# Macaron block with routed experts: four groups instead of two, 128-row expert blocks of both layers in one row, and the chains between the layers set between blocks

## The diff under test

The tokens are four groups of 8 tiles, and a block has 128 rows. As 4 groups x 2 layers x 23 blocks are 184 blocks, as many expert rows go through as before. All 184 blocks stand in one row on every engine, in unrolled code. The other work (statistics, splits, routes, reversals, convolution, combining, loads and stores) is cut into pieces, each with a place in units of blocks, and a `Side` issues the pieces between blocks. The row in DRAM carries, beside its parts and number, the token's probability; ScalarE applies it as it takes y out of PSUM, so that combining is two plain additions. The layer norm's output sums to zero over its channels, so channel 127 is left out of the product: its row of W1 is taken from the others, and b1 goes in its place, against a constant one in the transposed rows. The router's products are of float16 and bfloat16 parts instead of float32. The low product of W2 goes to the same place in PSUM as the others. A convolution channel takes 4 matmuls of up to 16 columns instead of 6, for each group. The Toeplitz matrices are loaded for each group anew, eight channels at a time.

```diff
-G = 2
+G = 4
 TG = NT // G
-BR = 2 * P
-NB = (TG * P * TOP_K - E) // BR + E
-ROW = 2 * D + 2
+NSB = (TG * P * TOP_K - E) // P + E
+ROW = D + 2
+NQ = LAYERS * G
+BLOCKS = NQ * NSB
+PAIRS = (NSB + 1) // 2
+XSR, XTR, HRING, YRING, YS, YG, XN = 6, 3, 3, 2, 6, 2, 4
+TO_ACT, TO_DVE, DVE_TO_ACT, ACT_TO_DVE = 2, 1.5, 1, 0.5
+WINDOW = 28
+START = NSB + 4
+MID = [conv_places(START + WINDOW * m, 2.5) for m in range(G)]
+ROUTE = [router_places(9 * q - 17) for q in range(G)] + \
+        [router_places(at["conv"] + CBLOCKS * at["conv_step"] + TO_DVE + 0.1) for at in MID]
+LAST = [{"comb": (G + m + 1) * NSB + 4} for m in range(G)]
...
+            def load_toeplitz(c):
+                b, slot = c % TCHUNKS, c % TRING
+                if c >= TRING:
+                    sp.wait_ge(s_cv, c - TRING + 1)
+                src = bass.AP(kern_d.tensor, 2, [[2, P], [2 * KPAD, P], [1, 2 * LENGTH]])
+                sp.dma_start(toep[:, slot * TC:(slot + 1) * TC, :], src[:, b * TC:(b + 1) * TC, :]).then_inc(s_toep[slot], 16)
...
+            def rows_side():
+                for q in range(1, NQ):
+                    for i in range(TOP_K * TG):
+                        yield ROUTE[q]["scatter"] + i * ROUTE[q]["scatter_step"]
+                        scatter_rows(q, i // TG, i % TG)
+
+            for i in range(TOP_K * TG):
+                scatter_rows(0, i // TG, i % TG)
+            side = Side(rows_side())
+            for n in range(BLOCKS):
+                scatter_outputs(n)
+                side.upto(n + 3)
...
+            def output(n):
+                np = pair_of(n)
+                act.wait_ge(s_y, n + 1)
+                if n >= YS:
+                    act.wait_ge(s_yst[n % YS], 16 * (n // YS))
+                weight = xs[:, np % XSR, n - first_block(np), D + 1:].bitcast(F32)
+                A.activation(ysb[:, n % YS, :], YB[n % YRING][:, 0:D], ACT.Copy, scale=weight).then_inc(s_ya, 1)
+            for n in range(BLOCKS):
+                relu(n)
+                if n >= 2:
+                    output(n - 2)
+                if loaded < NQ * PAIRS and first_block(loaded) <= n + 2:
+                    copy_rows(loaded)
+                    loaded += 1
+                side.upto(n)
...
+            for i in range(KEARLY):
+                kernel_sums(i)
+            side = Side(merged(statistics_side(), split_side(), route_side(), conv_side(), kernel_side(), results_side()))
+            side.upto(-0.1)
+            for n in range(BLOCKS):
+                expert_hidden(n)
+                side.upto(n)
...
+                for i, c in enumerate(channels):
+                    both = xhl[m][:, :, :, d].rearrange("p t s -> p s t")
+                    mm(bk[:, :, :, c], th0, both, True, False)
+                    mm(bk[:, :, 1::2, c], th1, xhl[m][:, 0::2, :, d].rearrange("p t s -> p s t"), False, False)
+                    mm(bk[:, 0, 1::2, c], tl1, xhl[m][:, 0::2, 0, d], False, False)
+                    last = mm(bk[:, 0, :, c], tl0, xhl[m][:, :, 0, d], False, True)
+            def hidden(n):
+                if j % RB == 0:
+                    pe.load(er, etab[0:1, q, j:j + RB])
+                e = pe.snap(er[j % RB], min_val=0, max_val=E - 1)
+                for k in range(HC):
+                    stationary(e, f"w1h{k}")
+                    stationary(e, f"w1l{k}")
+                for k in range(HC):
+                    o = b[:, k * P:(k + 1) * P]
+                    high, low = (w[k][:, bass.ds(e * P, P)] for w in (w1h, w1l))
+                    mm(o, high, xh, True, False)
+                    mm(o, high, xl, False, False)
+                    last = mm(o, low, xh, False, True)
+            def output(n):
+                weights = [w[k][:, bass.ds(e * P, D)] for k in range(HC) for w in (w2h, w2l)]
+                bias = b2w[0:96, bass.ds(e * D, D)]
+                for w in weights + [bias]:
+                    pe.lower_ap(w)
+                for k in range(HC):
+                    mm(o, hh[:, n % HRING, at], high, k == 0, False)
+                    mm(o, hl[:, n % HRING, at], high, False, False)
+                    mm(o, hh[:, n % HRING, at], low, False, False)
+                mm(o, selb[0:96, :], bias, False, True).then_inc(s_y, 1)
+            for n in range(BLOCKS):
+                if n + 2 < BLOCKS:
+                    hidden(n + 2)
+                if loaded < NQ * PAIRS and first_block(loaded) <= n + 4:
+                    transpose_rows(loaded)
+                    loaded += 1
+                output(n)
+                side.upto(n)
```

More of the change, by code:

```diff
@@ L28 @@
 CB = 32
[L29 to L55, removed]
@@ L58, in block_steps @@
[L58 to L78, removed]
@@ L81, in first, with first_block @@
-def first(n, count):
-    return isinstance(n, int) and n < count
+CBLOCKS = D // CB
+TC = 8
+TCHUNKS = D // TC
+TRING = 7
+XSR, XTR, HRING, YRING, YS, YG, XN = 6, 3, 3, 2, 6, 2, 4
+RB = 16
+KCH = 4
+KCHUNKS = N_STATE // KCH
+KEARLY = 6
+CH = P - 1
+NORMS = [("router", q) for q in range(G)] + [n for m in range(G) for n in (("conv", m), ("router", G + m))]
+ROUTER_NORM = [NORMS.index(("router", q)) for q in range(NQ)]
+CONV_NORM = [NORMS.index(("conv", m)) for m in range(G)]
+def first_block(np):
+    return np // PAIRS * NSB + 2 * (np % PAIRS)
@@ new lines, in blocks_of, with pair_of, __init__, upto @@
+def blocks_of(np):
+    return range(first_block(np), first_block(np) + (2 if 2 * (np % PAIRS) + 1 < NSB else 1))
+def pair_of(n):
+    return n // NSB * PAIRS + n % NSB // 2
+class Side:
+    def __init__(self, pieces):
+        self.pieces = pieces
+        self.at = next(pieces, None)
+    def upto(self, block):
+        while self.at is not None and self.at <= block:
+            self.at = next(self.pieces, None)
+    def rest(self):
+        self.upto(10 ** 6)
+def merged(*sides):
+    waiting = [[at, i, s] for i, s in enumerate(sides) for at in [next(s, None)] if at is not None]
+    while waiting:
+        first = min(waiting, key=lambda w: (w[0], w[1]))
+        yield first[0]
+        first[0] = next(first[2], None)
+        if first[0] is None:
+            waiting.remove(first)
@@ new lines, with router_places @@
+TO_ACT, TO_DVE, DVE_TO_ACT, ACT_TO_DVE = 2, 1.5, 1, 0.5
+TWO_BY_TWO = [0, 0.5, TO_ACT + 0.2, TO_ACT + 0.7]
+def router_places(start):
+    at = {"stat": start, "xn": start + 1 + DVE_TO_ACT}
+    at["split"] = at["xn"] + ACT_TO_DVE
+    at["logit"] = at["split"] + 0.1
+    at["route"] = at["logit"] + 2 * (TO_ACT + 0.1) + TO_DVE
+    at["exp"] = at["route"] + DVE_TO_ACT
+    at["gap"] = at["exp"] + ACT_TO_DVE + 0.5
+    at["choice"] = at["gap"] + DVE_TO_ACT
+    at["prefix"] = at["route"] + 1.1
+    at["slots"] = at["prefix"] + TO_DVE
+    at["scatter"], at["scatter_step"] = at["slots"] + 3, 0.7
+    return at
@@ L171, in macaron_kernel @@
         ends = sb("ends", [P, E])
[L172 to L183, removed]
@@ L203, in macaron_kernel @@
[L203 to L211, removed]
@@ new lines, in load_rows @@
+            def load_rows(np):
+                q, p = divmod(np, PAIRS)
+                if p == 0:
+                    for s in s_sc:
+                        sp.wait_ge(s, 16 * (TG // 2) * (q + 1))
+                if np >= XSR:
+                    for n in blocks_of(np - XSR):
+                        sp.wait_ge(s_yst[n % YS], 16 * (n // YS + 1))
+                count = len(blocks_of(np))
+                rows = slot_x[q][2 * p * P:(2 * p + count) * P, :].rearrange("(a p) c -> p a c", p=P)
+                sp.dma_start(xs[:, np % XSR, 0:count, :], rows).then_inc(s_xs[np % XSR], 16)
@@ new lines, in load_outputs @@
+            def load_outputs(q, u):
+                n = q * QUADS + u
+                if n == 0:
+                    sp.wait_ge(s_kinvc, 1)
+                if n >= YG:
+                    sp.wait_ge(s_comb, n - YG + 1)
+                if u == 0:
+                    for r in range(YS):
+                        sp.wait_ge(s_yst[r], scatters_of(r, (q + 1) * NSB))
+                rows = pair_y[q][SLOTS:, :].rearrange("(k t p) c -> p k t c", k=TOP_K, p=P)
+                for k in range(TOP_K):
+                    sp.dma_start(yg[:, n % YG, k, :, :], rows[:, k, 4 * u:4 * u + 4, :]).then_inc(s_yg[n % YG], 16)
@@ new lines, in outputs_side, with stores_side, fills_side @@
+            def outputs_side():
+                for q in range(NQ):
+                    at = MID[q] if q < G else LAST[q - G]
+                    for u in range(QUADS):
+                        yield at["comb"] + u - 1
+                        load_outputs(q, u)
+            def stores_side():
+                for g in range(G):
+                    for u in range(QUADS):
+                        yield LAST[g]["comb"] + u + 2
+                        store_out(g, u)
+            def fills_side():
+                for q in range(2, NQ):
+                    yield 0.1 + (q - 2)
+                    fill(q)
@@ L385, in _ @@
-            sp.wait_ge(s_out, 16 * NT // 2)
+            load_x(1)
```

(207 more changed lines are left out.)

1322 lines of the change are left out of this document (511 added, 811 removed).

## The program it belongs to

```python
def ffn(x):                              # x is 16 x 256 x 128, eight experts, two are chosen per token
    gate = softmax(x @ Wg + bg)
    h = relu(einsum('btc,ech->bteh', x, W1) + b1)          # 128 -> 512
    y = einsum('bteh,ehc->btec', h, W2) + b2               # 512 -> 128
    score, idx = top_k(gate, 2)
    return sum(take_along_axis(y, idx) * softmax(score))
def conv(x):                             # causal convolution of each channel over 256 positions
    kernel = einsum('dn,dnk->dk', C * B_bar, exp(log_A_bar * k))   # 64 states
    return fft_convolve(x, kernel) + D * x
x = x + 0.5 * ffn(layernorm(x))          # layer 0
x = x + conv(layernorm(x))
x = x + 0.5 * ffn(layernorm(x))          # layer 1
```

## Where the time went without the edit

| | before |
|---|---|
| median of the runs | 604.45 us |
| profiled execution, its own time | 607.45 us |
| its span in the profile | 605.5 us |
| TensorE matmul busy | 425.9 us (70%), 4,974 matmuls |
| VectorE busy | 405.3 us (67%) |
| GpSimd busy | 340.4 us (56%) |
| ScalarE busy | 277.9 us (46%) |
| chain that ended last | GpSimd 32%, issue 28%, TensorE 17%, VectorE 15%, DMA 6% |

### Profiler output for the unedited kernel

The page is one execution under the profiler, slowest core; times in us unless marked ns, Lnnn a source line. Parts: engine busy times, 40 slices in busy tenths (PEclk is TensorE's granted clock), DMA queues, the critical chain, the costliest instruction groups (busy, mean ns, idle before and its releaser), DMA issues.

```text
span 605.5 us, 16175 instructions
## 1 busy us (share of the span) xinstructions
PE 425.9 (70%) x4974; PEld 356.9 (59%) x4975; DVE 405.3 (67%) x1230; ACT 277.9 (46%) x611; POOL 340.4 (56%) x396
## 2 busy tenths in 40 slices
PE   0512221999788988898885993308999879999950
PEld 0501221888666777777682992306888657888840
DVE  8788583599776678999499668703554444766636
ACT  1502440699774555554324603204655535566620
POOL 3006487677777686655100007775777776888650
PEclk9999999999989999999655555557999998999995
DMA  7996012232232799961450401113232323433417
GB/s 216 366 440 246 27 44 83 80 89 83 79 87 80 224 374 329 320 216 45 123 178 2 141 4 44 53 50 89 87 96 78 87 79 89 120 118 111 150 48 208
DMA packets 76338, 81.47 MB, mean 135 GB/s; under 512 B 9128, under 2 KB 67712, under 8 KB 75776
## 3 DMA queue, kind: packets, MB, share of 16 engines
q1 hardware_dynamic: 64048, 55.98, 30.1%
q0 software_dynamic: 11520, 24.73, 11.5%
q10 hardware_dynamic: 720, 0.11, 0.1%
HBM read 45.83 MB, written 34.96 MB: 133 GB/s over the span
## 4 chain that ended last, share of the span: by engine, by line
POOL 32%; issue 28%; PE 17%; DVE 15%; DMA 6%; SPq 1%; ACT 1%; POOLq 0%; DVEq 0%; ACTq 0%
POOL slot_x L465 19%; PE bank L1039 16%; POOL pair_y L476 12%; DVE hsplit L866 2%; DMA xs<-slot_x 2%; DVE xa L906 2%; DMA slot_x<-xrow,slots 2%; DMA pair_y<-ysb,rowid 1%; PE bank L1091 1%; DMA xs<-pair_y 1%; DVE st L690 1%; DVE ysb L873 1%; DVE toep L981 1%; DVE xm L950 1%; PE bank L1060 1%
## 5 line engine op out<-in xcount | busy, mean ns | idle before, releaser
L476 POOL DMA_INDIRECT pair_y<-ysb,rowid x184 | 178.4, 970 | 84.1 <-issue 49.2
L866 DVE SCALAR_TENSOR_TENSOR hsplit<-bank,hsplit 128x512 f16<-128x512 f32 x184 | 122.6, 688 | 64.5 <-ACT hsplit L579 61.3
L1039 PE MATMUL bank<-xt,w1p 128*128 128x256 f16 x1104 | 153.8, 277 | 0.0
L1039 PE MATMUL bank<-w2p,hsplit 128*128 x1472 | 138.7, 248 | 19.2 <-DVE hsplit L866 17.5
L465 POOL DMA_INDIRECT slot_x<-xrow,slots x128 | 128.0, 1000 | 40.2 <-issue 34.4
L1039 PEld LDWEIGHTS bank<-w2p,hsplit 128*128 128x128 f16 x1472 | 115.8, 99 | 35.4 <-issue 26.1
L1039 PEld LDWEIGHTS bank<-xt,w1p 128*128 x1104 | 109.4, 99 | 31.2 <-issue 1.9
L579 ACT ACTIVATE hsplit<-bank 128x512 f16<-128x512 f32 x184 | 107.8, 597 | 39.1 <-PE bank L1039 37.3
L588 ACT ACTIVATE ysb<-bank 128x256 f32<-128x256 f32 x92 | 35.4, 384 | 97.8 <-PE bank L1039 79.3
L572 ACT ACTIVATE xt<-bank 128x512 f16<-128x512 f16 x92 | 54.4, 595 | 41.8 <-PE bank L1091 41.1
L1039 PE MATMUL bank<-sel,b1rows 128*128 x184 | 71.5, 388 | 1.3 <-ACT xt L572 1.3
(11 more groups left out here) (152 smaller groups left out, 445.1 us busy)
## 6 DMA issues: line engine op xcount, KB each, us to landing
toep<-kern_d SPq DMA_DIRECT2D x16, 896.0 KB
slot_x<-toep SPq DMA_DIRECT2D x4, 2967.0 KB, 20.9
xs<-slot_x SPq DMA_DIRECT2D x92, 129.0 KB
yg<-pair_y POOLq DMA_DIRECT2D x32, 128.0 KB
toep<-kern_d SPq DMA_DIRECT2D x2, 2048.0 KB, 8.6
pair_y<-ysb,rowid POOLq DMA_INDIRECT x184, 2.2
xa<-in_L_attn_x_dram SPq DMA_DIRECT2D x4, 512.0 KB, 7.2
toep<-in_L_ffn_W_dram SPq DMA_DIRECT2D x1, 2048.0 KB, 13.2
```

The source lines that it names most:

```text
L476: pool.indirect_dma_start(out=pair_y[layer][g], out_offset=bass.IndirectOffsetOnAxis(ap=row, axis=0), in_=ysb[:, n % YS_RING, a, :], in_of ...
L866: V.scalar_tensor_tensor(hl[:, v % 2, half], HB[2 * (v % 2) + j][:, :], 0.0, hh[:, v % 2, half], ALU.max, ALU.subtract).then_inc(s_hl, 1)
L1039: return nc.tensor.matmul(o, lhsT=a, rhs=b, start=start, stop=stop)
```

## Expected

The prediction took TensorE, just over GpSimd, to bound the row of blocks. Head 75 us, blocks 410 us and tail 12 us summed to 497 us, between 466 and 550, with chance 0.95 of being faster.

## Measured

Slower: a run takes 20.5% more time than it did.

The changed kernel takes 728.56 us (four runs, 728.08 to 729.72) against 604.58 us before (604.02 to 605.43): the ratio is 1.2052, with a 95% interval of 1.2031 to 1.2073. The profiled execution took 729.72 us, with a span of 728.0 us. Of the kernels of the experiments, the one with small Toeplitz loads and the one with both edits had one execution each that ran longer at a lower granted clock, and it is left out of their numbers.

The account below looks back on a forecast made before the run.

Parts of the forecast that it names:

- The bound of a block: All 184 blocks: TensorE, at 2.27 us a block, binds just over GpSimd at 2.03 us; VectorE and ScalarE stay below.
- TensorE's own part: Expert matmuls of one 128-row block: 1.48 us by columns, at most 2.7 us with weight loads, estimated 1.8 us.
- The prediction's way to a slower end: TensorE's queue can't keep up in unrolled code: 3.0 us a block, 639 us in all; slower had chance 0.04.
- An average over the row: GpSimd beside the 184 blocks: 296 scatters left, at 1.26 us each, make 373 us, 2.03 us a block.
- The head: Before the first block: x, weights, route, 16 scatters of 1.26 us, early kernel sums; about 75 us instead of 105.
- The tail: At the end: one scatter, one load, two additions and a store of a smaller group; about 12 us instead of 25.
- the prediction's terms for the blocks: TensorE over all blocks: 331 us expert work, 62 us convolution, about 25 us router, 418 us; the sum used 410.
- The gap between the layers: Between the layers, as from 350 to 365 us, TensorE ran no expert block; the middle's chains now go between blocks.

Follow-up runs that it names:

- both edits: Changed kernel with the Toeplitz loads after the first seven at an eighth of their size and a single load of expert-number registers: 629.0 us, ratio 1.0373.

## Looking back

### Why the prediction missed

**The outcome and its main cause.** The prediction said 497 us (466 to 550), faster; measured were 728.6 us against 604.6 us, a ratio of 1.205. The main cause of the loss is two new kinds of stop for TensorE between the blocks, and they were shown by taking them away: the Toeplitz matrices are loaded again for every group, 64 MB instead of 18 MB, and TensorE loads its expert numbers 16 registers at a time. With the later Toeplitz loads at an eighth of their size the kernel took 673.5 us; with a single load of registers, 702.3 us; with both, 629.0 us. These kernels leave out most of the later matrices, or the choice of experts after the first 16 blocks, and do the same number of matmuls. So 99.6 us of the 124 us by which the change is slower hang on these two, and the kernel without them is still 3.7% slower than the one before. The other 132 us to the predicted 497 us are misses of several terms, below; of these only a few microseconds were tested.

**The bound of a block.** The prediction took TensorE for 2.27 us a block and GpSimd for 2.03 us, on average over 184 blocks, and let the larger one, TensorE, set the time of the whole row. That step failed: TensorE does not bind. In the changed kernel a block takes 3.3 us, with TensorE busy for 61% of the span. The bound was looked for among the busy times of the engines, and neither the DMA queue nor the register loads were in the sum. TensorE's own part was smaller than predicted, not larger: at full clock its short matmuls come every 56 ns, 50 of them in 2.80 us, so that a block costs it about 1.6 us where the prediction has 1.8 us.

**The Toeplitz loads.** Missing from the sum, though the diff states them: 64 loads of 1 MB where there were 16 of 0.9 MB and two of 2 MB. In the stretches where they run, the DMA engines are full, and a load of expert rows (130 KB, on the same queue behind them) lands after 9.5 us instead of 2.3 us and takes 2.93 us to issue instead of 0.36 us. The records of the DMA engines give a mean of 51 ns for each piece of 1 KB there; 1,024 pieces on 16 engines are 3.3 us for a load and 209 us for 64. The Trainium skill, page "DMA: Bandwidth & Descriptors", section "Queues, rings and completion order", says that a hardware queue has one ring on each of the 16 DMA engines and that descriptors are consumed in ring order. The late landings of this trace (9.5 us) agree with it. Whether rows would be late by as much if the matrices came through another queue was not tried. What is shown is that the bytes of the 57 later loads cost 55 us.

**The register loads.** The prediction's way to a slower end was TensorE's queue, which couldn't keep up with 27 matmuls, 27 loads and 17 computed addresses. That isn't what happened: in the last group matmuls follow each other at 56 ns through whole blocks, and with the late rows and the register loads removed a block took 1.72 us there. What did stop it is one instruction, not their number: a load of 16 registers took 3.8 to 4.1 us, 15 times, and 14.9 us the first time. Before, loads of up to 4 registers took 0.3 to 1.2 us. Alone, the single load saved 26 us, as half of the stop turned into a wait for late rows (110.4 to 138.8 us); with small Toeplitz loads it saved 44.5 us.

**The clock.** The prediction's 1.8 us a block has no term for a lower clock between stops. The same 7,502 matmuls kept TensorE busy for 445.9 us in the changed kernel, at a mean granted clock of 0.84, and for 412.7 us with the two main costs removed, at 0.90. Behind a stop of 15.6 us the granted clock was 0.52, and 50 matmuls took 5.17 us instead of 2.80. So the two costs also made the work between them slower; how much of the 33 us reached the end is not shown.

**An average over the row.** Spreading 296 scatters evenly gave 2.03 us a block, but 48 of the 112 slot scatters are those of groups 1 to 3 in layer 0, and they have to be done before those groups' blocks, that is within the first 69 blocks and, as placed, within the first 35. Between blocks 12 and 23 of the kernel without the two main costs (140 to 175 us), GpSimd's scatters follow each other every 1.26 us, and VectorE, with the kernel sums, routes and splits, is busy for 31.76 of 35 us. With the two main costs removed the first 46 blocks took 151 us (106 to 257 us), 3.3 us each, where the prediction has 104 us; the other 138 took 354 us, 2.6 us each, against 313 us. Of the 354 us, 15.6 are one stop before the last group, in which TensorE waits for the scatters of its rows. Issuing the first seven Toeplitz loads apart gave 8 us at the end; shortening VectorE's sums brought block 23 forward by 6 us and the end by 2 us, inside the spread. The chain of waits points at GpSimd from about block 7 to block 24, and at the combining of group 0's outputs in the stop of 16 us behind them; both were read, not tested.

**The head.** Predicted 75 us, measured 106 us to the first ReLU. Its chain in the changed kernel:

```profile
47.73 2.12 POOL slot_x L486
...
57.33 6.55 POOL slot_x L486
...
78.02 2.27 DMA slot_x<-xrow,slots
80.36 2.16 DMA xs<-slot_x
...
85.34 14.03 issue
99.38 2.74 PE bank L1008 x24
```

The 16 scatters begin at 47.7 us and take 31 us instead of 20: they are 1.6 to 6.6 us long at first, and shorter later. Their rows are there at 82.5 us and transposed two microseconds later, but TensorE stands from 84.2 to 99.1 us in its first load of registers. With the fills of the slot buffers spread out, that load took 9.0 instead of 14.9 us and the first ReLU began 7 us earlier, but the kernel took 726.1 us (720.5 to 728.9): the head was no longer what the end hung on.

**The tail** was nearly right: 728.0 - 712 = 16 us from the last ReLU, predicted 12, before 605.5 - 581 = 25.

**The sum of the misses.** Of 728.6 - 497 = 232 us, 99.6 are the two main costs. The rest, in the kernel without them: head 31, first 46 blocks 47, the other 138 blocks 41, tail 4, and 7 because the prediction's terms for the blocks give 418 us and its sum takes 410, without a reason; together 130 of 132 us. This says where the time lies, not what causes it.

**What was right.** The gap between the layers went away (131 us from the last ReLU of layer 0 to the first of layer 1, now none), and unrolled blocks of 128 rows are as fast as blocks of 256 where almost nothing stands between them (1.72 us against half of 3.39 us, in the kernel without the two main costs). It didn't pay, as all 184 blocks became slower by 1.4 us on average, which is about 260 us.

### What to carry to other kernels

Before summing engines, sum the bytes that each queue moves in each stretch, and ask which small, urgent load stands in line behind the large ones: a copy that is loaded once more for each group costs through what it delays. Work set between blocks has to be budgeted where it is placed, not over the whole row, because what must be ready early crowds the beginning. And two stops on one engine hide each other: take both away together before calling either small (26 and 55 us alone, 99.6 us together).

### What the runs showed of the hardware

TensorE's load of registers from a table in on-chip memory is dear: 3.8 to 4.1 us for 16, that is about 0.25 us a register, in every kernel of this case that has it after the first block, 3.80 us too with the DMA engines full (at 270.6 us). The Trainium skill, page "Runtime: NRT & Kernel Launch", section "Instruction fetch mechanics", puts the runtime's own register loads, which come from HBM by that page, at about 200 ns a register even in bulk. The trace of these loads from on-chip memory shows a cost of the same kind, a little more. Before, loads of four took 0.33 to 0.53 us early in layer 0 and 0.77 to 1.22 us later, and no run here tells why; their numbers were of four bytes and not of one, so the two kernels don't compare by the number of registers alone. The first load of 16 took 14.9 us beside five fills of 1.5 MB and 9.0 us with the fills spread.

The same 50 matmuls of 128 columns, weight loads included, took 2.80 us at a granted clock of 1.00 and 5.17 us at 0.52, which is nearly all at the lower level (1.2 GHz) and not the upper (2.4 GHz); TensorE had waited for 12.5 us before the slow ones.

A VectorE busy for 31.76 of 35 us was only part of the bound: 40 of its instructions cut to a sixteenth of their columns brought block 23 forward by 6 us, and the end by no more than the spread.
